# Weight loads in four transfers, and another split of the cross-attention softmax between ScalarE and VectorE

## The diff under test

Each 1 MB piece of self-attention weights is loaded as four transfers of 256 KB; from the fifth piece on they are issued in four successive steps. In the cross-attention VectorE's reduction gives the negated largest score, ScalarE's exponential reads the scores in PSUM with that as bias, one head at a time (four instructions per block), and accumulates the sum; the subtraction and the sum on VectorE are gone. VectorE copies the second and third turned block, ScalarE the first and fourth. The next round's mask matmul waits for the exponentials in place of the subtraction.

```diff
+        def quarters_loaded(n):
+            return [(k, e) for k in range(4 * NHG) for e in range(KC)
+                    if load_step(k) + (e if k >= 4 else 0) == n]
...
-                sp.dma_start(stages[:, k % 2, :, :], piece_src(k)).then_inc(s[f"wld{k % 2}"], 16)
+                sp.dma_start(stages[:, k % 2, e, :], piece_src(k)[:, e, :]
+                             ).then_inc(s[f"wld{k % 2}"], 16)
...
             def split_hi(k):
-                act.wait_ge(s[f"wld{k % 2}"], 16 * (k // 2 + 1))
+                act.wait_ge(s[f"wld{k % 2}"], 16 * KC * (k // 2 + 1))
...
+                def take_turned(b, i):
+                    act.wait_ge(c["pT"], g * 4 * GB + 4 * b + i + 1)
+                    if b:
+                        act.wait_ge(c["pv"], g * 4 * GB + 4 * b)
+                    act.activation(cpT[0:S, i, :, :],
+                                   ps[0:S, 4 + i % 2, 0:HG * S].rearrange("p (h t) -> p h t", h=HG),
+                                   ACT.Copy).then_inc(c["pTe"], 1)
+                def exponentials(b, i):
+                    act.wait_ge(c["mx"], g * 4 * GB + 4 * b + i + 1)
+                    if b:
+                        act.wait_ge(c["pT"], g * 4 * GB + 4 * (b - 1) + i + 1)
+                    for m in range(HG):
+                        op = act.activation(cprobs[0:S, i, m, :], ps[0:S, i, m * S:(m + 1) * S],
+                                            ACT.Exp, bias=cmx[0:S, i, m:m + 1],
+                                            accum_out=cden[0:S, i, m:m + 1])
+                    op.then_inc(c["exp"], 1)
                 for b in range(nb + 1):
-                    for i in range(4):
-                        if b:
-                            r = 4 * (b - 1) + i
-                            act.wait_ge(c["pT"], g * 4 * GB + r + 1)
-                            if b >= 2:
-                                act.wait_ge(c["pv"], g * 4 * GB + 4 * (b - 1))
-                            act.activation(cpT[0:S, i, :, :],
-                                           ps[0:S, 4 + i % 2, 0:HG * S].rearrange(
-                                               "p (h t) -> p h t", h=HG),
-                                           ACT.Copy).then_inc(c["pTe"], 1)
-                        if b < nb:
-                            act.wait_ge(c["sub"], g * 4 * GB + 4 * b + i + 1)
-                            act.activation(cprobs[0:S, i, :, :], cprobs[0:S, i, :, :],
-                                           ACT.Exp).then_inc(c["exp"], 1)
+                    if b:
+                        take_turned(b - 1, 0)
+                    if b < nb:
+                        exponentials(b, 0)
+                        exponentials(b, 1)
+                    if b:
+                        take_turned(b - 1, 3)
+                    if b < nb:
+                        exponentials(b, 2)
+                        exponentials(b, 3)
...
-                def shift_scores(b, i):
+                def largest_scores(b, i):
                     n = g * 4 * GB + 4 * b + i
-                    sc = ps[0:S, i, 0:HG * S].rearrange("p (h t) -> p h t", h=HG)
                     dve.wait_ge(c["sc"], n + 1)
-                    dve.tensor_reduce(cmx[0:S, i, :], sc, AX.X, ALU.max).then_inc(c["mx"], 1)
+                    dve.tensor_reduce(cmx[0:S, i, :],
+                                      ps[0:S, i, 0:HG * S].rearrange("p (h t) -> p h t", h=HG),
+                                      AX.X, ALU.max, negate=True).then_inc(c["mx"], 1)
+                def take_turned(b, i):
+                    dve.wait_ge(c["pT"], g * 4 * GB + 4 * b + i + 1)
                     if b:
-                        dve.wait_ge(c["pT"], n - 3)
-                    dve.wait_ge(c["mx"], n + 1)
-                    dve.tensor_tensor(cprobs[0:S, i, :, :], sc,
-                                      cmx[0:S, i, :].unsqueeze(2).to_broadcast([S, HG, S]),
-                                      ALU.subtract).then_inc(c["sub"], 1)
-                def sum_probs(b, i):
+                        dve.wait_ge(c["pv"], g * 4 * GB + 4 * b)
+                    dve.tensor_copy(cpT[0:S, i, :, :],
+                                    ps[0:S, 4 + i % 2, 0:HG * S].rearrange("p (h t) -> p h t", h=HG)
+                                    ).then_inc(c["pTd"], 1)
+                def invert_sum(b, i):
                     n = g * 4 * GB + 4 * b + i
                     dve.wait_ge(c["exp"], n + 1)
-                    dve.tensor_reduce(cden[0:S, i, :], cprobs[0:S, i, :, :], AX.X,
-                                      ALU.add).then_inc(c["den"], 1)
-                    dve.wait_ge(c["den"], n + 1)
                     dve.reciprocal(crden[0:S, i, :], cden[0:S, i, :]).then_inc(c["rden"], 1)
...
                         for i in range(4):
-                            shift_scores(b, i)
-                            if i:
-                                sum_probs(b, i - 1)
-                        sum_probs(b, 3)
+                            largest_scores(b, i)
+                            if b and i >= 2:
+                                take_turned(b - 1, i - 1)
+                        for i in range(4):
+                            invert_sum(b, i)
...
                 def mix(b):
-                    pe.wait_ge(c["pTe"], g * 4 * GB + 4 * b)
+                    pe.wait_ge(c["pTe"], g * 2 * GB + 2 * b)
+                    pe.wait_ge(c["pTd"], g * 2 * GB + 2 * b)
...
-                                pe.wait_ge(c["sub"], g * 4 * GB + 4 * (b - 1) + i + 1)
+                                pe.wait_ge(c["exp"], g * 4 * GB + 4 * (b - 1) + i + 1)
...
-                                pe.wait_ge(c["pTe"], g * 4 * GB + 4 * (b - 1) + i - 1)
+                                pe.wait_ge(c[("pTe", "pTd")[i - 2]], g * 2 * GB + 2 * (b - 1) + 1)
```

More of the change, by code:

```diff
@@ L275, in decoder_layer @@
         names = ("wld0 wld1 whi wlo wkv mask rank y yn_in ctx out bst mv var rstd yn lnT lnhi lnlo "
-                 "qp qpe ck cke v ve sc mx sub exp den rden norm pT pTe pv ohi olo w x2 "
+                 "qp qpe ck cke v ve sc mx exp rden norm pT pTe pTd pv ohi olo w x2 "
                  "rl top rexp chain spread mT mTe a am ahi alo base gb sg0 ub lora gs us sgs "
@@ L327, in pieces_split @@
             return [k for k in range(4 * NHG) if split_step(k) == n]
-        def pieces_loaded(n):
-            return [k for k in range(4 * NHG) if load_step(k) == n]
+        def quarters_loaded(n):
+            return [(k, e) for k in range(4 * NHG) for e in range(KC)
+                    if load_step(k) + (e if k >= 4 else 0) == n]
         def turn_slots(u):
@@ L500, in load_piece_b, with load_quarter @@
                     "p (c n) -> p c n", c=chunks), src).then_inc(c[f"wld{slot_b(n)}"], 16)
-            def load_piece(k):
+            def load_quarter(k, e):
                 if k >= 2:
                     sp.wait_ge(s["wlo"], k - 1)
-                sp.dma_start(stages[:, k % 2, :, :], piece_src(k)).then_inc(s[f"wld{k % 2}"], 16)
+                sp.dma_start(stages[:, k % 2, e, :], piece_src(k)[:, e, :]
+                             ).then_inc(s[f"wld{k % 2}"], 16)
             def load_x(u):
@@ L571, in _ @@
                     load_x(u)
-                for k in pieces_loaded(n):
-                    load_piece(k)
+                for k, e in quarters_loaded(n):
+                    load_quarter(k, e)
                 if n == FIRST_STEP + 1:
@@ L1232, in cross_attention @@
                         dve.wait_ge(c["y"], g * 16 + 16)
+                        take_turned(b - 1, 1)
                         for k, t in enumerate(early):
                             add_residual(t)
+                            if k == 0:
+                                take_turned(b - 1, 2)
                             if k == 1:
@@ L1605, in cross_attention @@
                                 if i == 1:
-                                    pe.wait_ge(c["sub"], g * 4 * GB + 4 * nb)
+                                    pe.wait_ge(c["exp"], g * 4 * GB + 4 * nb)
                                 project(early[i - 1])
```

## The computation

```python
# self-attention: x is 32 x 100 x 512, wq, wk, wv are 512 x 16 x 128, wo is 16 x 128 x 512
q = jnp.einsum('bse,ehd->bshd', x, wq)      # k, v alike; q and k are then RMS-normed
...
# cross-attention: 16 heads of 32, keys and values from ctx (first 100 rows are reached by the mask)
scores = jnp.einsum('bhqd,bhkd->bhqk', qh, kh) * inv_sqrt_d
scores = jnp.where(causal, scores, jnp.finfo(scores.dtype).min)
attn = jax.nn.softmax(scores, axis=-1)
out = jnp.einsum('bhqk,bhkd->bhqd', attn, vh)
return out.transpose(0, 2, 1, 3).reshape(b, sq, H) @ Wout.T
```

## The kernel as it stood

| what | value |
|---|---|
| time, median of 3 | 2654.82 us |
| the profiled execution, time / span | 2650.35 us / 2648.3 us |
| TensorE, VectorE, ScalarE, GpSimd busy | 2473.2, 1655.5, 1271.5, 868.1 us |
| stretch 300 to 640 us (self-attention): TensorE busy | 333.28 of 340 us |
| stretch 1746.60 to 1755.80 us (one round of cross-attention): TensorE / VectorE / ScalarE / GpSimd busy | 7.99 / 7.72 / 4.23 / 3.33 of 9.20 us |
| weight loads of 1024 KB: median from issue to landing | 6.5 to 7.9 us |

### Its profile

One profiled execution on the slowest core, in us unless ns is written; L12 is line 12 of the kernel. 1 busy time (PEld: TensorE's weight loads), 2 busy tenths in 40 slices (PEclk: granted clock), 3 DMA queues, 4 the chain that ended last, 5 costly groups with the idle time before them and its releaser, 6 DMA issues.

```text
span 2648.3 us, 47124 instructions
## 1 busy us (share of the span) xinstructions
PE 2473.2 (93%) x16390; PEld 1331.7 (50%) x16390; DVE 1655.5 (63%) x3781; ACT 1271.5 (48%) x3266; POOL 868.1 (33%) x801
## 2 busy tenths in 40 slices
PE   6999999999999999999769999989989989989998
PEld 3445554555544555444344464464455455455466
DVE  7777756566666657666475565575665665665544
ACT  4555555555555556555335434434434534443423
POOL 3333333333333333333123323323323322423412
PEclk9999999999999999999769999999999999999999
DMA  5777677776766767787220001001001001000000
GB/s 152 159 183 169 141 167 160 153 171 146 168 151 161 161 153 178 177 181 169 82 79 1 16 2 36 16 1 36 16 1 36 12 6 36 3 15 24 7 17 7
DMA packets 454611, 235.18 MB, mean 89 GB/s; under 512 B 388328, under 2 KB 391016, under 8 KB 454376
## 3 DMA queue, kind: packets, MB, share of 16 engines
q1 hardware_dynamic: 454376, 232.07, 37.7%
HBM read 78.66 MB, written 32.77 MB: 42 GB/s over the span
## 4 chain that ended last, share of the span: by engine, by line
PE 79%; DVE 12%; issue 4%; ACT 3%; POOL 1%; DMA 1%; SPq 1%; DVEq 0%; ACTq 0%; POOLq 0%
PE ps L1358 22%; PE ps L1359 21%; PE ps L1360 21%; DVE mem L1192 2%; PE ps L1491 2%; DVE mem L1196 2%; PE ps L1493 2%; PE ps L1492 2%; PE ps L1501 1%; PE ps L1505 1%; PE ps L1503 1%; PE ps L1544 1%; PE ps L1589 1%; PE ps L1563 1%; PE ps L1532 1%
## 5 line engine op out<-in xcount | busy, mean ns | idle before, releaser
L1358 PE MATMUL ps<-mem 128*128 128x512 f16 (+6 forms) x3924 | 1203.1, 326 | 71.4 <-issue 29.4
L1359 PE MATMUL ps<-mem 128*128 128x512 f16 (+6 forms) x3924 | 1216.7, 325 | 0.0
L1360 PE MATMUL ps<-mem 128*128 128x512 f16 (+6 forms) x3924 | 1200.5, 325 | 0.0
L1358 PEld LDWEIGHTS ps<-mem 128*128 128x128 f16 (+3 forms) x3924 | 407.0, 104 | 391.9 <-issue 78.5
L1360 PEld LDWEIGHTS ps<-mem 128*128 128x128 f16 (+3 forms) x3924 | 408.0, 104 | 311.2 <-issue 8.7
L1359 PEld LDWEIGHTS ps<-mem 128*128 128x128 f16 (+3 forms) x3924 | 409.8, 104 | 300.6 <-issue 9.9
L697 POOL TENSOR_TENSOR mem<-mem 128x500 f32<-128x500 f32 (+1 forms) x231 | 269.8, 1168 | 354.6 <-ACT mem L932 197.8
L647 POOL TENSOR_TENSOR mem<-mem 128x8 f32<-128x8 f32 x100 | 163.7, 1637 | 518.6 <-DVE mem L1004 518.6
L793 ACT ACTIVATE mem<-ps,mem 100x100 f32<-100x100 f32 x512 | 169.2, 345 | 224.1 <-DVE mem L1034 223.1
L1314 DVE TENSOR_TENSOR mem<-mem 128x500 f16<-128x500 f32 (+1 forms) x231 | 144.4, 648 | 188.2 <-ACT mem L914 184.4
L711 POOL TENSOR_TENSOR mem<-mem 100x400 f32<-100x400 f32 x128 | 107.7, 853 | 345.7 <-DVE mem L1206 345.7
(11 more groups left out here) (121 smaller groups left out, 3151.7 us busy)
## 6 DMA issues: line engine op xcount, KB each, us to landing
x<-mem SPq DMA_DIRECT2D x100, 256.0 KB, 2.8
mem<-x SPq DMA_DIRECT2D x75, 256.0 KB, 3.4
mem<-in_x SPq DMA_DIRECT2D x50, 256.0 KB, 3.5
mem<-x SPq DMA_DIRECT2D x12, 1000.0 KB
mem<-mem SPq DMA_DIRECT2D x32, 200.0 KB
out<-mem SPq DMA_DIRECT2D x6, 1000.0 KB
mem<-in_wq SPq DMA_DIRECT2D x4, 1024.0 KB, 6.5
mem<-in_wk SPq DMA_DIRECT2D x4, 1024.0 KB, 6.7
```

Source lines behind the costliest of these rows:

```text
L1358: pe.matmul(out_ap, ah, bh, start=(i == 0), stop=False)
L1359: pe.matmul(out_ap, ah, bl, start=False, stop=False)
L1360: mm = pe.matmul(out_ap, al, bh, start=False, stop=(i == len(pairs) - 1))
```

## A guess before measuring

The prediction took the cross-attention round to be bound by TensorE's wait for ScalarE's late fourth copy. Rounds -23, first group's splits +2 and loads -1 us summed to -22 us: 2633 us, between 2624 and 2644.

## Measured

New time over old: 0.9866, so faster.

The changed kernel took 2619.06 us (median of 4 runs, 2615.97 to 2620.80) against 2654.79 us before in the same comparison: 35.7 us faster, ratio 0.9866 (95% interval 0.9851 to 0.9881). The profiled executions lie closer together, 2618.98 against 2650.35 us, because the profiled execution of before was itself 4.4 us faster than the median of before.

The account below looks back on a forecast made before the run.

Parts of the forecast that it names:

- the bound of the round: Cross-attention round of 9.23 us: TensorE stands 1.21 us for ScalarE's copy of the fourth turned block, 33.0 us over 25 rounds.
- the size of a round's gain: Cross-attention: mixing matmuls start and scores arrive 1.2 us earlier, about where TensorE's own work ends; 1.1 us taken per round.
- the first group: Cross-attention's first group of batches: ScalarE and VectorE also split weights there, now behind longer exponentials, costing +2 us.
- the loads: Self-attention: TensorE's gaps do not sit at weight loads, so four 256 KB transfers give -1 us, from -6 to +4.
- five passes per block: Cross-attention: each exponential waits for VectorE's five passes per block; the change takes the subtraction and the sum from it.
- The chained exponentials with their sums: Cross-attention, ScalarE: 16 exponentials per round start 0.32 us apart, 1.3 us per block with the sum's readout.
- The feared other side: Cross-attention: exponential plus readout takes 0.34 + 0.20 us, a round 10.2 us and more, about 2680 us; chance of slower 0.04.
- 21 rounds: Cross-attention: four rounds in each of five groups and one in the last gain 1.1 us each, -23 us.
- a draw: First round of a cross-attention group: 0.6 us and four blocks of 1.3 us against the subtractions' 5.9 us, no gain.

Follow-up runs that it names:

- second comparison: Changed kernel and the softmax part alone (1 MB loads), unedited, rerun on one chip beside the kernel before: 2619.69 and 2624.39 us against 2652.02 us.

## Afterwards

### Why the prediction was right in direction and 14 us short

The main cause of the measured outcome is the softmax part: in the cross-attention rounds TensorE no longer waits 1.2 us for ScalarE's copy of the fourth turned block. With the softmax part alone, the weight loads left as they were, the kernel took 2625.57 us and, in a second comparison, 2624.39 us, 27 to 28 us below the kernel before; the changed kernel stands 32.3 to 35.7 us below it. The forecast was -22 us, 2633 us, with 2624 as the low end; 2619.06 us lies outside. The direction, the bound of the round and the size of a round's gain held. Two terms of the sum failed: the first group, forecast at +2 us and measured at -3.7, and the loads, forecast at -1 us and measured at -4.7 beside the softmax part.

- The round waits for ScalarE's last copy, not for TensorE's work: held. The waits of the mixing matmuls on that copy fell from 33.0 to 3.9 us. With all four copies left on ScalarE, the fourth behind twelve of the new, longer exponentials, that wait grew to 52.1 us, a round took 10.1 us in place of 9.23, and the kernel took 2675.33 us, 22.7 us more than before. VectorE was rid of the subtraction and the sum there as well. So handing VectorE's two passes to ScalarE is a loss by itself; with two copies on VectorE and the fourth ahead of the last two blocks of exponentials it pays. These last two came together, and no run parts them.
- The prediction said that VectorE makes five passes per block. The profile before has four (largest score, subtraction, sum, inverse); no term of the sum rests on the fifth.
- A round gains 1.1 us: measured 1.19 us (three rounds in 24.12 against 27.69 us). TensorE is now busy 7.86 of 7.86 us in such a round, so it is the bound.
- The chained exponentials with their sums cost 0.32 us each: held, they start 0.32 to 0.33 us apart although the two records add to 0.54 us, as the readout of one overlaps the next. The feared other side (0.54 us each, about 2680 us) needed the records to add up. The Trainium skill ("ScalarE: Activation LUTs", "Rules for kernel authors") budgets about 0.3 us for each activation and 0.83 ns for each element; an estimate by it for 100 elements is 0.38 us, near the 0.34 to 0.46 us that each record lasts here, while the distance between starts is the shorter 0.32 us.
- 21 rounds (four in each of five groups, one in the last) give -23 us: the size held, in part by luck. Over the six groups behind the first the profile of the changed kernel is 20.6 us shorter than that of before, and 24.6 us shorter than those of two other kernels with the old cross-attention. The last group's round gained nothing: TensorE is busy 10.49 of 10.49 us in it, before the change as after. In the third group the first four rounds, of which the first was forecast as a draw and takes 7.2 to 7.3 us in both, give 3.5 us (34.90 us before, 31.38 after) and the rest of the group 0.2 us less than nothing (168.39 before, 168.62 after), although the last round no longer waits 1.2 us. TensorE now stands 2.8 us at the head of the feed-forward part for VectorE's widening of the expert choice, in place of 0.5 us, and then runs at half rate, granted clock 0.50, for 3.4 us; a later wait of 2.0 us for VectorE is gone. So the fourth gain of the group is used up there. The rounds that gained make up some 18 us (three in each of five groups, 1.19 us each); the rest lies outside them, and a part of it changes with the half-rate stretches from one execution to the next.
- The first group, which also splits weights, costs +2 us: wrong in sign, -3.7 us, a miss of 5.7 us and the largest one. The group took 213.6 to 214.2 us in three profiles with the old cross-attention and 209.9 to 210.8 us in four with the new one. The forecast put the splits behind longer exponentials. But the new exponentials read the scores in PSUM and no longer wait for VectorE's subtraction, so ScalarE is done with them sooner: in the third round its split starts 6.09 us into the round in place of 6.55. VectorE's split waits for ScalarE's and starts 8.15 us into the round in place of 8.47. The four rounds took 43.65 us in place of 46.12.
- The loads give -1 us, with gaps that do not sit at loads: this step failed in its mechanism too. Some gaps do follow loads: in the kernel before a 1 MB load was issued at 751.65 us, the transposes of keys and queries issued at 753.64 us landed 7.0 us later, and TensorE stood 2.06 us for them and soon after ran its matmuls at half rate, granted clock 0.54 over 3.7 us. With the quarters over four steps the landing took 5.5 us and the gap was 0.56 us, with no half-rate stretch behind it. With four quarters in one step the gap was 2.77 us and the kernel took 2656.97 us, not faster than before. I had looked at where gaps lay and not at what had been issued ahead of the transfer that ended them.
- The load part's exact worth stays open. Alone it measured a ratio of 0.9999 (0.9987 to 1.0012), 1.7 us between the medians; on top of the softmax part it measured 4.7 us in one comparison and 6.0 us between the medians of eight runs each. Self-attention ended at 1295.2, 1296.6 and 1300.9 us in three profiles with the spread loads, and at 1301.5, 1302.5, 1303.4 and 1304.8 us in four with 1 MB loads: 5.5 us between the means, one execution each. Three steps behind the last weight load the same profiles are 4.8 us apart in the mean and do not overlap. I take 2 to 6 us, and the spread gives part of it back where later quarters meet steps without a load.
- The sum: the softmax part was forecast at -21 us (-23 and +2) and measured -27.0 and -27.6 us in two comparisons; the loads were forecast at -1 us and measured -4.7 us in the second. Together that is the second comparison's 32.3 us. The first comparison's 35.7 us are 3.4 us more, within what the runs scatter. By the profiles of before and after alone the softmax part is worth 24.3 us, as the profile of before came from an execution of 2650.35 us, 4.4 us below the median of its comparison. Part of that scatter is TensorE's clock: two other kernels with the same cross-attention code took 1349.3 and 1349.4 us from the first scores to the end, the profile of before 1344.9, and groups with a half-rate stretch behind one 2.0 us wait took 204.7 to 204.9 us, those without 203.2 to 203.3.

How the burst reaches the transposes has a rule in the Trainium skill: "On each SDMA engine descriptors are consumed in ring order" ("DMA: Bandwidth & Descriptors", "Queues, rings and completion order"). The trace is in line with it: all these transfers are issued by one engine, and in the step followed above the transposes behind 1 MB land 1.5 us later than those behind 256 KB (7.0 against 5.5 us). That the order is the reason, and not the bytes that share the engines, no run here shows.

### What to carry to other kernels

When an engine both feeds the bottleneck (copies out of PSUM) and starts the next round (exponentials), put the copy that the bottleneck waits for ahead of work that is needed later, and give copies to an idler engine; price the order, not the sum of busy times. Before counting a round's gain for every round, look which of them TensorE fills already. Ask of every large load what is queued behind it in the same step: in the step followed here a gap of 2 us cost nearly twice that through the clock; it shrank when the bytes were spread over steps, and stayed when they were only cut into smaller transfers. With runs of one kernel up to 15 us apart, a term of 2 us cannot be priced by a few runs; the profiles' step marks price it better, once the stretches at half rate are told apart.

### What the runs showed of the hardware

- An idle gap of 2.06 us in self-attention was followed by matmuls 0.43 us apart in place of 0.21, granted clock 0.54 over 761.4 to 765.1 us; after the gap of 0.56 us in the changed kernel the clock stayed at 1.00.
- The same gap does not always do it. In three profiles with the old cross-attention TensorE waited 1.9 to 2.2 us at one place of the feed-forward part eleven times; a half-rate stretch came behind eight of them and not behind the other three, and cost 1.5 us each time.
- The clock also fell with no idle gap. In the changed kernel TensorE was busy 4.20 of 4.20 us, the last 2.5 us of it with matmuls of 8 columns, and the granted clock was 0.50 right behind:

```profile
1569.50:1573.70 4.20, 4.20 (x53) 3.55 (x51) 0.69 (x1) 0.00 (x0) 0.00 (x0) 1.00 0.06 19
1573.70:1577.00 3.30, 3.30 (x15) 1.51 (x14) 1.90 (x10) 0.23 (x1) 0.00 (x0) 0.50 0.58 173
```

- Exponentials that accumulate a sum start 0.32 us apart for 100 elements on 100 partitions, with an activation record of 0.34 to 0.46 us and a readout record of 0.19 to 0.32 us: adding records would overstate 16 of them by more than 3 us per round.
